# Edge flags and types of a graph kernel: made once as bytes and broadcast, in place of integer rows per tile

## The edit

During group 0 of the dense stage SyncE loads the sorted types beside the destinations, as 100 rows of 125. VectorE compares each destination with the next one on these rows and writes flags and types as bytes. SyncE stores them to DRAM at the end of group 0, waits until they have landed, and broadcasts both rows of 12,500 bytes to 128 partitions. The loads, compares and type copies of each attention tile are gone, and so are their semaphores.

```diff
+        slot_bytes = nc.dram_tensor("slot_bytes", (2, E), u8, kind="Internal").ap()
+        type_row = descents[:, 0:P].bitcast(i32)
+        byte_row = num_row[:, 3, :].bitcast(u8)[:, 0:2 * P].rearrange("b (w p) -> b w p", w=2)
...
+            def spread_bytes():
+
+                sp.wait_ge(idx_steps, 1)
+                for w in range(2):
+                    sp.dma_start(blocks_of(slot_bytes[w, :]), byte_row[:, w, :]).then_inc(bytes_stored, 16)
+                sp.wait_ge(bytes_stored, 32)
+                sp.dma_start(same[:, 1:E], slot_bytes[0, 0:E - 1].partition_broadcast(128)).then_inc(bytes_in, 16)
+                sp.dma_start(types, slot_bytes[1, :].partition_broadcast(128)).then_inc(bytes_in, 16)
...
                 move_rows(sp, f_tiles[g, :, :, :], rows4(zero_rows[:]), slots_zeroed)
+                if isinstance(g, int) and g == 0:
+                    spread_bytes()
...
-                sp.dma_start(typ[:, b, :], bcast(flat(s_type)[all_of(i)])).then_inc(a_edges_in[b], 16)
...
             def attend(i, b, last):
-                if not last:
-                    edge_load(i + 1, 1 - b)
...
-                dve.wait_ge(edges_in, 64)
+                dve.wait_ge(edges_in, 80)
+                v.memset(same[:, 0:1], 0)
+                v.tensor_tensor(byte_row[:, 0, :], dst_row[:], nxt_row[:], ALU.is_equal)
+                v.tensor_copy(byte_row[:, 1, :], type_row)
...
-                dve.wait_ge(a_edges_in[b], uses(i, b, 32) + 32)
-                v.tensor_tensor(same[:, all_of(i)], win[:, b, 1:T + 1], win[:, b, 0:T], ALU.is_equal).then_inc(a_dve, 1)
-                at(i, "same")
+                if isinstance(i, int) and i == 0:
+                    dve.wait_ge(bytes_in, 32)
                 v.tensor_scalar(BK[:], same[:, all_of(i)], 1.0, FAR, ALU.subtract, ALU.mult).then_inc(a_dve, 1)
...
-                act.wait_ge(a_edges_in[b], uses(i, b, 32) + 32)
-                a.activation(types[:, all_of(i)], typ[:, b, :], ACT.Copy).then_inc(a_types, 1)
```

More of the change, by code:

```diff
@@ L240, in gnn_kernel @@
         N1 = carve(P, 2, J * D)
[L241 to L244, removed]
         a_stats = sb("a_stats", [P, J, 6])
@@ L337, in gnn_kernel @@
         a_rows_in = [sem(f"a_rows_in{b}") for b in range(2)]
-        a_edges_in = [sem(f"a_edges_in{b}") for b in range(2)]
+        bytes_stored = sem("bytes_stored")
+        bytes_in = sem("bytes_in")
         a_src_turned = sem("a_src_turned")
@@ L349, in gnn_kernel @@
         a_weight = sem("a_weight")
-        a_types = sem("a_types")
         a_out = sem("a_out")
@@ L402, in gnn_kernel @@
         b_o_put = [sem(f"b_o_put{b}") for b in range(2)]
-        A_STEPS = ("leaky", "same", "back", "carry", "max", "lift", "decay_arg", "weight_arg", "weighted", "sum_w", "sum_v")
+        A_STEPS = ("leaky", "back", "carry", "max", "lift", "decay_arg", "weight_arg", "weighted", "sum_w", "sum_v")
         def a_count(i, step):
@@ L503, in load_slots @@
                                        (nxt_row[0:NB - 1, :], blocks_of(d[1:E - P + 1])),
-                                       (nxt_row[NB - 1:NB, 0:P - 1], d[E - P + 1:E].rearrange("(b p) -> b p", b=1))):
+                                       (nxt_row[NB - 1:NB, 0:P - 1], d[E - P + 1:E].rearrange("(b p) -> b p", b=1)),
+                                       (type_row, blocks_of(flat(s_type)))):
                     sp.dma_start(dst_ap, src_ap).then_inc(edges_in, 16)
+            def spread_bytes():
[5 more added lines that the diff above has]
+                sp.dma_start(types, slot_bytes[1, :].partition_broadcast(128)).then_inc(bytes_in, 16)
             def group(g, par, last):
@@ L566, in store_normed @@
                 move_rows(sp, f_tiles[i, :, :, :], rows4(N1[:, b, :]), a_f1_stored[b])
-            sp.wait_ge(a_open, 2)
-            edge_load(0, 0)
             run(sp, attend, ET, 3)
@@ L768, in _ @@
                     pool.wait_ge(d_pairs_stored[b][l], MOVED * ((NG + 1 - b) // 2))
-            p.memset(win[:, 0, 0:1], -1).then_inc(a_open, 1)
             p.memset(MX[:, 0, 0:1], 0.0).then_inc(a_open, 1)
-            pool.wait_ge(a_open, 2)
+            pool.wait_ge(a_open, 1)
             def fetch(i, b, w):
@@ L796, in _ @@
             pool.wait_ge(a_feat, ET)
-            pool.wait_ge(a_types, ET)
             for b, n in ((0, (ET + 1) // 2), (1, ET // 2)):
```

## The computation

```python
h = maximum(layernorm(x), 0)
# layer 0: attention, softmax over the edges of one destination
wh = h @ W
e = leaky_relu(s_src[src] + s_dst[dst], 0.2)
ex = exp(e - segment_max(e, dst)[dst])
x = x + segment_sum(ex / segment_sum(ex, dst)[dst] * wh[src], dst)
# layer 1: three GRU steps, then a gated readout
h = maximum(layernorm(x), 0)
for _ in range(3):
    t = einsum('nd,kod->kno', h, W_et) + b_et[:, None, :]
    h = gru_cell(segment_sum(t[etypes, src], dst), h, ...)
x = x + sigmoid(concat([h, features]) @ i_w.T + i_b) * (h @ j_w.T + j_b)
```

## Where the time went without the edit

| what | value |
|---|---|
| time, median of 3 runs | 2479.12 us (2478.77 to 2481.0) |
| the profiled execution: time, span | 2484.68 us, 2482.8 us |
| dense stage, attention stage, steps | to about 1250, 1250 to 1619, 1619 to 2483 us |
| busy over the span: PE, DVE, ACT, POOL | 86%, 74%, 60%, 65% |
| gathers of the attention stage (L782), 200 | 143.4 + 131.3 = 274.7 us busy on POOL |
| broadcasts of types and destinations | 250 KB each, 4.2 and 3.5 us to landing |
| granted TensorE clock, 1400 to 1500 us | 0.67 |

### Profiler output for the unedited kernel

One profiled execution on the slowest core, in us unless ns is written; L12 is line 12 of the kernel. 1 busy time (PEld: TensorE's weight loads), 2 busy tenths in 40 slices (PEclk: granted clock), 3 DMA queues, 4 the chain that ended last, 5 costly groups with the idle time before them and its releaser, 6 DMA issues. The chain is left out here.

```text
span 2482.8 us, 37109 instructions
## 1 busy us (share of the span) xinstructions
PE 2140.2 (86%) x7934; PEld 1326.3 (53%) x7934; DVE 1834.6 (74%) x3214; ACT 1497.4 (60%) x2703; POOL 1618.7 (65%) x1478
## 2 busy tenths in 40 slices
PE   5898999999999999999946666579988997888886
PEld 3565555655655655565524333346655665555544
DVE  5666766777777777777647888869987997776665
ACT  5777777788788778878736566635542443222222
POOL 3336676667667667666278888478847773667665
PEclk9999999999999999999966666689998999999998
DMA  4446544544544444444334444312211222111221
GB/s 119 129 134 124 125 123 131 137 130 131 145 133 134 139 132 124 138 139 132 101 104 132 134 133 133 101 49 60 59 48 47 61 60 52 39 49 50 50 56 41
DMA packets 263792, 251.79 MB, mean 101 GB/s; under 512 B 67112, under 2 KB 203329, under 8 KB 263738
## 3 DMA queue, kind: packets, MB, share of 16 engines
q1 hardware_dynamic: 203490, 206.22, 28.9%
q0 software_dynamic: 59200, 44.60, 8.2%
q10 hardware_dynamic: 1048, 0.40, 0.1%
HBM read 84.79 MB, written 166.80 MB: 101 GB/s over the span
## 5 line engine op out<-in xcount | busy, mean ns | idle before, releaser
L740 POOL TENSOR_TENSOR arena<-arena 128x500 f32<-128x500 f32 x300 | 374.5, 1252 | 369.4 <-ACT arena L1245 357.0
L1462 PE MATMUL bank<-arena 128*128 128x500 f32 x1200 | 540.4, 586 | 3.3 <-DVE arena L968 3.3
L812 POOL DMA_INDIRECT work<-h_rows,h_idx x300 | 398.5, 1328 | 102.6 <-issue 86.7
L1462 PEld LDWEIGHTS bank<-arena 128*128 128x128 f32 x1200 | 212.6, 191 | 189.2 <-issue 166.4
L953 DVE SCALAR_TENSOR_TENSOR bank<-bank,bias_h,arena 128x500 f32<-128x500 f32 x300 | 222.1, 740 | 101.2 <-PE bank L1462 45.3
L1610 PE MATMUL bank<-work,Wet 128*128 128x500 f32 x600 | 264.3, 583 | 6.5 <-DVE work L1106 6.5
L1240 ACT ACTIVATE arena<-bank,bias_g 128x500 f32<-128x500 f32 x300 | 204.3, 681 | 78.9 <-PE bank L1468 62.0
L964 DVE SCALAR_TENSOR_TENSOR bank<-arena,bank 128x500 f32<-128x500 f32 x300 | 203.0, 677 | 63.1 <-ACT bank L1226 62.4
L1457 PEld LDWEIGHTS bank<-ident,arena 128*125 128x125 f32 x1200 | 176.9, 188 | 130.4 <-issue 91.5
L1245 ACT ACTIVATE arena<-bank,bias_g 128x500 f32<-128x500 f32 x300 | 204.5, 682 | 54.0 <-DVE bank L964 29.3
L1361 ACT ACTIVATE step_parts<-arena 128x500 fp32r (+1 forms) x75 | 46.6, 621 | 307.0 <-PE bank L1647 306.1
(11 more groups left out here) (198 smaller groups left out, 4979.9 us busy)
## 6 DMA issues: line engine op xcount, KB each, us to landing
h_rows<-arena SPq DMA_DIRECT2D x100, 448.0 KB
h_rows<-arena SPq DMA_DIRECT2D x200, 224.0 KB
arena<-in_x SPq DMA_DIRECT2D x100, 224.0 KB
out<-arena SPq DMA_DIRECT2D x100, 224.0 KB
h_rows<-work SPq DMA_DIRECT2D x75, 224.0 KB
work<-slot_type SPq DMA_DIRECT2D x25, 250.0 KB, 4.2
work<-slot_dst SPq DMA_DIRECT2D x24, 250.5 KB, 3.5
h_rows<-zero_rows SPq DMA_DIRECT2D x25, 224.0 KB
```

The costliest lines, as they stand in the source:

```text
L740: p.tensor_tensor(Keep[:, l % 2, :], Zg[:, l % 2, :], Fd[:, par * LANES + l, :] if s == 0 else Hd[:, l, :], ALU.mult).then_inc(d_keep, 1)
L812: p.indirect_dma_start(HG[:, b, j * D:(j + 1) * D], None, h_rows[t], bass.IndirectOffsetOnAxis(ap=(h_idx if t else h0_idx)[:, k:k + 1], ax ...
L1462: return m.matmul(out_bank, Whh[:, k, :], Hd[:, l, :], start=True, stop=True)
```

## Timing with the edit

New time over old: 1.0041, so close to no change.

The changed kernel takes 2491.66 us (median of five, 2489.26 to 2492.84) against 2479.12 us. The ratio to the kernel before is 1.0041 with a 95% interval of 1.0027 to 1.0055: slower by 10 us, between 7 and 14 (the two medians alone differ by 12.5). Single executions of one kernel scatter by as much: the kernel before took 2478.43 to 2490.09 us in 17 later runs, with a median of 2484.41. So two profiled executions are compared stage by stage, not by their spans (2482.8 and 2487.5 us).

What follows compares the result with a forecast made beforehand. GpSimd's issue of 200 indirect gathers was taken to bound the attention stage, with TensorE full in the dense stage. The terms -3, -1.5 and +4 us summed to about nothing: 2478.5 us, range 2466 to 2490.

Steps and rivals of the forecast that it cites:

- 3 us gained because gathers meet VectorE less often: Attention stage: without the compare, fewer gathers meet VectorE, saving an estimated 3 us of the 33 us above the gather floor.
- 1.5 us gained in the tail of attention: Tail from 1585 to 1619 us, a chain through VectorE: it loses one or two compares, 1.5 us.
- 4 us lost to one stall behind the broadcast: Dense stage: loads of x stand behind the 3.2 MB broadcast on SyncE's queue, an estimated single stall of 4 us.
- let the broadcast end at 99 us: Dense stage: the broadcast starts at about 87 us and takes 12 us at 133 GB/s, to 99 us.
- 96.05 us as the time at which VectorE needs the first load of x: Dense stage: loads of x are issued from 89.88 us, and VectorE needs the first at 96.05 us.
- GpSimd sets the pace of attention: Attention stage: GpSimd's gathers are the limit, eight gathers and gaps making 12.1 us per tile, with tiles every 13.5 us.
- called the compare off the path: Attention stage: the 0.67 us of VectorE removed from each tile does not set the pace.
- gathers last longer when they begin inside some VectorE operations: Attention stage: gathers begun while VectorE works on SBUF operands take longer, one 2.12 us against a median of 1.21.

## Afterwards

### Why the prediction was wrong

It said 2478.5 us, no change, as the sum of three terms: 3 us gained because gathers meet VectorE less often, 1.5 us gained in the tail of attention, 4 us lost to one stall behind the broadcast. Measured was 2491.66 us against 2479.12 us, a ratio of 1.0041 (1.0027 to 1.0055), so a loss of 10 us, between 7 and 14. Two steps failed: the stall was sized from the wrong row, and the gains were booked on an engine that did not set the pace.

**The main cause: one broadcast of 3.2 MB in dense group 1.** It is put on SyncE's queue at 86.6 us, ahead of the loads of x, and keeps the DMA engines 86% busy. The first load lands at 100.4 us, 6.2 us after VectorE wants it, in a stage in which TensorE is otherwise always busy. With the broadcasts alone moved to the entry of the attention stage, the kernel was level with the one before (ratio 1.0004, 0.9992 to 1.0016). With the broadcast alone added to the kernel before, and attention left as it was, it lost 8 us (ratio 1.0033, 1.0020 to 1.0045).

**The stall was seen and sized too small.** The prediction let the broadcast end at 99 us, took 96.05 us as the time at which VectorE needs the first load of x, and wrote down a stall of 4 us. The end was about right: the second broadcast landed at 98.0 us. The step that failed is the time of the need. VectorE takes the statistics of the next group's x four times in a group, and 96.05 us is the second time; the first, before the change, was at 93.30 us. The first load also landed 2.4 us after the broadcast and not with it. So the wait was 6.2 us in the changed kernel, and 8.0 and 8.5 us in two more with the same broadcast. TensorE still had work when VectorE stopped at 94.2 us; it ran out at 99.1 us and stood idle for 4.1 us, to 103.2 us. That this equals the 4 us of the prediction is luck, as these came from the wrong row.

**A cost that the sum lacked: the clock.** When TensorE started again it ran at least 4.3 us at a granted clock of 0.50, where before the change it had 1.00. Half of those 4.3 us, 2.1, is an estimate of that loss; with the idle 4.1 us it comes to 6.2, and group 1 grew by 6.1 us, from 52.0 to 58.1. VectorE was busy almost throughout the same 4.3 us (4.26), so no run shows the share of the clock by itself. Group 1 took 58.1 to 59.4 us in the three kernels with the wait of 6 us or more, 52.0 to 53.5 in the three others.

**"GpSimd sets the pace of attention" was wrong.** GpSimd, which gathers the rows of the edges, waited for almost nothing but its own issue, and eight gathers and the tile agreed at about 13.5 us, so the prediction took it for the limit. Two loops of nearly the same length lay side by side. From first to last gather, eight gathers took 13.4 us on average before the change and 13.2 us after it, while the tile took 13.53 us both times: the 24 tile periods remained at 324.8 us. The second loop runs from VectorE's last scan of a tile through TensorE's transposes back to VectorE's normalisation, then through the running maximum and ScalarE's exponentials to the next scans. One more VectorE addition of 0.68 us in it made each period 0.55 us longer in one run, 338.1 us for 24, while GpSimd's gathers took 333 us as they had before.

**Why 0.67 us of VectorE less per tile gave nothing.** The removed compare stood between the last scan and a reciprocal that needs TensorE's result of that scan. From scan to reciprocal a tile took 3.17 us on average before and 3.08 us after. VectorE's wait for TensorE grew from 6.3 to 18.5 us between 1300 and 1580 us, and its wait for ScalarE by 2.6 us; the removed compares came to 13.4 us there. The prediction had called the compare off the path, but only because it took GpSimd for the path, and it booked a gain by way of GpSimd.

**The gain of 3 us had nothing to come from.** It rested on gathers that begin while VectorE is inside the compare and so last longer. In the trace before the change none of the 200 gathers begins inside one of the 25 compares: the gathers keep step with VectorE's tile, and in most tiles the one nearest to the compare began about 0.3 us ahead of it or in the scan before it. The gather time on GpSimd did fall, from 274.7 to 268.4 us, but that can't be put down to the compare: with the broadcast alone, and the compare in place, it was 271.6 us.

**The tail gained nothing either.** The 1.5 us booked for the end of the stage are not there: from the first gather of attention to the first gather of the next stage it was 371.3 us before and 371.2 us after.

**Half seen:** gathers last longer when they begin inside some VectorE operations. The one that began inside a scan with two inputs from SBUF, 0.14 us after the scan's start, took 2.12 us, and the median gather took 1.21. The Trainium skill, in "GPSIMD Engine Reference", section 1 (Specifications), says that GpSimd shares its SBUF interface with VectorE and meets contention with instructions that have two SBUF inputs; that gather agrees with it.

**What stays open.** Groups 1 and 2 together took 101.1 us before the change and with the broadcasts moved, and 106.0 to 107.5 us in the three kernels with the long wait. The traces so show 4.9 to 6.4 us of loss, where the timed loss is 7 to 14 us for the change and 5 to 11 us for the broadcast alone. Single executions of one kernel scatter by 12 to 17 us, so whether anything beyond these groups is lost can't be said. With both gains at nothing and the 6.1 us of group 1 for the stall, the sum would have been about 2485 us. Nor is it settled whether the loads were late because they stood behind the broadcast in one queue or because all DMA engines were full: issued from ScalarE's queue the broadcast left a wait of 2.1 us, but it had also begun 6.3 us earlier, and the first load again landed about 2 us after it. The Trainium skill, in "DMA: Bandwidth & Descriptors", section "Queues, rings and completion order", says that an engine consumes one queue's descriptors in ring order and takes turns between queues; no run here shows it apart from the earlier start.

### What to carry to other kernels

An engine that waits for nothing need not be the only limit: compare its period with the serial loop through the other engines, and ask of every removed instruction which wait stands right after it. Work that is gathered into one bulk transfer needs a place where the queue and the DMA engines have slack, and the price of a bad place is the wait of the first small load behind it. Before a row is taken for the first use of a load, look whether the same line stands earlier in the group. A gain that is a few tenths of a microsecond per tile is read from tile periods in the trace, not from spans that scatter by 12 us; even the periods of two kernels with the same work differed by 3.1 us in 24.

### What was not expected of the hardware

- After 4.1 us without work TensorE came back at a granted clock of 0.50, its 1.2 GHz level, and kept it for at least 4.3 us (103.2 to 107.5 us). With the broadcast alone added to the kernel before, it also came back at 0.50, after 6.0 us without work.
- In the stretch with the long-row broadcast data moved at 340 GB/s with the DMA engines 86% busy. The mix of the attention stage before moved 133 GB/s at 49%, which would make 233 GB/s at 86%.
- None of 200 gathers began inside one of the 25 compares, with the kernel before and with the broadcast alone added to it: GpSimd and VectorE kept step over most of the stage, and a chance of meeting that is worked out from busy shares does not hold here.
- The dense stage, which TensorE fills, varies: groups 2 to 24 took 1110 to 1120 us in six profiled executions, one of each kernel, though their work there is the same.
